# Conditioning rows of the odd token groups by one-hot products on TensorE, and half of the transposes' copies on VectorE

### What is the reference?

```python
def cond(x, subjects, weights, bias):          # weights: 8 x 32 x 32
    w = weights[subjects]
    b = bias[subjects]
    out = jnp.einsum('bct,bcd->bdt', x, w)
    return out + b[:, :, None]

x = x + moe(cond(x, subjects, weights, bias), ...)     # softmax router, top 2 of 8, plus a shared expert
x = x + ffn(adapted_linear(x, ...), ...)
```

### What does the change do?

VectorE picks the matrices of groups 0, 2, 4 and 6 only. For groups 1, 3, 5 and 7 GpSimd makes four one-hot tiles (`hot_odd`), TensorE multiplies the table with them into columns 128 to 255 of banks 4 to 7 (`odd_picked`), and VectorE copies these into `wrow` (`odd_rows`); all four groups are done at once, ahead of `condition(0)`. A new input `odd` (subjects, keys and table) is loaded ahead of x. ScalarE copies bank 6 of each group's transposes and VectorE bank 7; whoever used the pair waits for both. The products with ones that fill TensorE's early waits go from 48 to 22. The bias is now copied by ScalarE once the first of the odd products is there.

```diff
--- before.py
+++ after.py
@@ -56,6 +56,14 @@
 C_PACK = C_J + P
 C_TOKEN = C_PACK + SLOT_TILES
 C_COLS = C_TOKEN + TILES
+
+
+QUADS = 4
+ODD = BATCH // 2
+O_KEY = ODD
+O_ONE = O_KEY + QUADS
+O_TAB = O_ONE + 1
+O_COLS = O_TAB + 2 * CH
 MIDDLE = TOK // 2
 FP8_MAX = 240.0
 LAST = ((0, 2, 6), (2, 3, 4), (3, 4, 5))
@@ -65,7 +73,7 @@
     return min(2, USED_TILES - 2 * i)
 
 
-def adaln_ffn(nc, front_in, pick_in, adapters, consts, table, x, gate, sw13, sw2, rw13, rw2, l1w, scal, wgate, wlin, out, kept, slots_out):
+def adaln_ffn(nc, front_in, pick_in, odd_in, adapters, consts, table, x, gate, sw13, sw2, rw13, rw2, l1w, scal, wgate, wlin, out, kept, slots_out):
     x_t = x.rearrange("(g j p) f -> g p j f", j=GT, p=P)
     out_t = out.rearrange("(g j p) f -> g p j f", j=GT, p=P)
     kept_t = kept.rearrange("(g j p) f -> g p j f", j=GT, p=P)
@@ -107,6 +115,8 @@
         front = at("front", [P, TILES + E], I32, early)
         pick = at("pick", [E, BATCH + CH + 2], I32, early)
         hot_out = at("hot_out", [E, BATCH], F32, early)
+        odd = at("odd", [P, O_COLS], I32, early)
+        hot_odd = at("hot_odd", [P, QUADS, ODD], F32, early)
         xtr_last = at("xtr_last", [P, GT, D], F32, early)
         bias = at("bias", [P, TILES], F32, early)
         gatew = at("gatew", [P, KC, E], F32, early)
@@ -265,8 +275,8 @@
                 S[name] = sem(name)
             return S[name]
 
-        for name in ("ids_in front_in pick_in table_in const_in shapes_in gate_in sw_in hot_ready rows_ready c_link c_prep out_ready bias_made bias_ready "
-                     "cond_done xt_ready T_done xtT_ready gate_spread raw_done raw_kept logit_psum "
+        for name in ("ids_in front_in pick_in table_in const_in shapes_in gate_in sw_in hot_ready odd_in odd_ready odd_picked odd_rows rows_ready c_link c_prep out_ready bias_ready "
+                     "cond_done xt_ready T_done xtT_by_act xtT_by_dve gate_spread raw_done raw_kept logit_psum "
                      "m_sub m_exp r_ob r_rank r_digits r_lanes r_places r_listed r_perm r_expert sw_hi sw_split "
                      "r_equal r_scaled xs_hi xs_split g_done u_done sil_ready h_ready hh_ready hs_split z_done z_added "
                      "rw_hi rw_split "
@@ -294,6 +304,13 @@
             return (tabr[:, :, :].unsqueeze(1).broadcast_to(shape),
                     hot[:, t0:t1, :].unsqueeze(2).broadcast_to(shape))
 
+        def wait_xT(engine, i):
+            engine.wait_ge(s("xtT_by_act"), i + 1)
+            engine.wait_ge(s("xtT_by_dve"), i + 1)
+
+        def odd_bank(r):
+            return bank[(5, 4, 6, 7)[r]][:, P:2 * P]
+
         block = ctx.enter_context(nc.Block())
 
 
@@ -301,6 +318,7 @@
         def _(sp):
             sp.dma_start(tabr[:, :, :].rearrange("p j e -> p (j e)"), table).then_inc(s("table_in"), 16)
 
+            sp.dma_start(odd[:, :], odd_in).then_inc(s("odd_in"), 16)
             sp.dma_start(xres[:, 0:2, :], x_t[0][:, 0:2, :]).then_inc(x_first[0], 16)
             sp.dma_start(cst[:, 0:C_BLK], consts[:, 0:C_BLK]).then_inc(s("shapes_in"), 16)
             def load_x(g):
@@ -382,6 +400,10 @@
             pool.wait_ge(s("pick_in"), 16)
             pool.tensor_scalar(hot_out[:, :], pick[:, 0:BATCH], pick[:, BATCH + CH:BATCH + CH + 1].bitcast(F32),
                               pick[:, BATCH + CH + 1:].bitcast(F32), ALU.is_equal, ALU.mult).then_inc(s("out_ready"), 1)
+            pool.wait_ge(s("odd_in"), 16)
+            for q in range(QUADS):
+                pool.tensor_scalar(hot_odd[:, q, :], odd[:, 0:ODD], odd[:, O_KEY + q:O_KEY + q + 1].bitcast(F32),
+                                   odd[:, O_ONE:O_ONE + 1].bitcast(F32), ALU.is_equal, ALU.mult).then_inc(s("odd_ready"), 1)
             pool.wait_ge(s("gate_in"), 32)
             pool.wait_ge(s("gate_spread"), 1)
             for m in range(HALF):
@@ -391,7 +413,7 @@
             for k in range(KC):
                 pool.tensor_copy(sw13h[:, k, :], swst[:, k * 2 * SHARED:(k + 1) * 2 * SHARED]).then_inc(s("sw_hi"), 1)
             def shared_x_hi(i):
-                pool.wait_ge(s("xtT_ready"), i * 2 + 2)
+                wait_xT(pool, i)
                 pool.tensor_copy(x_hi_of(i).rearrange("p a b -> p (a b)"), xT_of(i)[:, :, :].rearrange("p a b -> p (a b)")
                                  ).then_inc(s("xs_hi"), 1)
 
@@ -485,7 +507,7 @@
                                    bias=bias[:, i * GT + b:i * GT + b + 1]).then_inc(s("xt_ready"), 1)
 
             def shared_x_hi(i):
-                act.wait_ge(s("xtT_ready"), i * 2 + 2)
+                wait_xT(act, i)
                 act.wait_ge(s("xs_hi"), i)
                 if i >= 2:
                     act.wait_ge(s("u_done"), (i - 1 if i <= EARLY else i) * 3)
@@ -493,15 +515,14 @@
                                ACT.Copy).then_inc(s("xs_hi"), 1)
 
             def keep_xT(i):
-                for c in range(KC):
-                    act.wait_ge(s("T_done"), i * KC + c + 1)
-                    act.activation(xT_of(i)[:, c, :], bank[6 + c][:, :], ACT.Copy).then_inc(s("xtT_ready"), 1)
+                act.wait_ge(s("T_done"), i * KC + 1)
+                act.activation(xT_of(i)[:, 0, :], bank[6][:, :], ACT.Copy).then_inc(s("xtT_by_act"), 1)
 
             def keep_raw(h):
                 act.wait_ge(s("raw_done"), h + 1)
                 act.activation(lraw[:, h, :], bank[4 + h][:, 0:P], ACT.Copy).then_inc(s("raw_kept"), 1)
 
-            act.wait_ge(s("bias_made"), 1)
+            act.wait_ge(s("odd_picked"), 1)
             act.activation(bias[:, :], bank[5][:, 0:TILES], ACT.Copy).then_inc(s("bias_ready"), 1)
             conditioned(0)
             for g in range(1, GROUPS):
@@ -733,6 +754,17 @@
             def weigh_rows(t0, t1):
                 link(dve.tensor_tensor(prod[:, 0:t1 - t0], *picks(t0, t1), ALU.mult))
 
+            def odd_rows(r):
+                if r == 0:
+                    dve.wait_ge(s("bias_ready"), 1)
+                dve.wait_ge(s("odd_picked"), r + 1)
+                dve.tensor_copy(wrow[:, :, r * E:(r + 1) * E].rearrange("p (h two j) d -> p h two j d", two=2, j=GT)[:, :, 1],
+                                odd_bank(r).rearrange("p (d h j) -> p h j d", d=E, j=GT)).then_inc(s("odd_rows"), 1)
+
+            def keep_xT(i):
+                dve.wait_ge(s("T_done"), i * KC + 2)
+                dve.tensor_copy(xT_of(i)[:, 1, :], bank[7][:, :]).then_inc(s("xtT_by_dve"), 1)
+
             def add_rows(t0, t1):
                 dve.tensor_reduce(wrow[:, t0:t1, :].rearrange("p t j -> p (t j)"),
                                   prod[:, 0:t1 - t0].rearrange("p t j e -> p (t j) e"), AX.X, ALU.add
@@ -765,12 +797,25 @@
                                       sw2h[:, :, :].bitcast(F32).rearrange("p a b -> p (a b)"), ALU.subtract
                                       ).then_inc(s("sw_split"), 1)
 
-            for i in range(1, GROUPS):
-                weigh_rows(i * GT, (i + 1) * GT)
-                add_rows(i * GT, (i + 1) * GT)
+            for r in range(BPT):
+                odd_rows(r)
+            weigh_rows(2 * GT, 3 * GT)
+            add_rows(2 * GT, 3 * GT)
+            weigh_rows(4 * GT, 5 * GT)
+            keep_xT(0)
+            add_rows(4 * GT, 5 * GT)
+            keep_xT(1)
+            keep_xT(2)
+            weigh_rows(6 * GT, 7 * GT)
+            keep_xT(3)
+            add_rows(6 * GT, 7 * GT)
+            keep_xT(4)
             shared_weight_lo(0)
+            keep_xT(5)
             shared_weight_lo(1)
+            keep_xT(6)
             shared_x_lo(0)
+            keep_xT(7)
             shared_weight_lo(2)
             dve.wait_ge(s("shapes_in"), 16)
             dve.wait_ge(s("const_in"), 16)
@@ -1189,7 +1234,10 @@
                 return pe.matmul(dst, ah, bh, start=False, stop=last, skip_group_check=True)
 
             def condition(i):
-                pe.wait_ge(s("rows_ready"), i + 1)
+                if i % 2 == 0:
+                    pe.wait_ge(s("rows_ready"), i // 2 + 1)
+                elif i == 1:
+                    pe.wait_ge(s("odd_rows"), BPT)
                 for sem_in in x_first if i == 0 else [x_in[i]]:
                     pe.wait_ge(sem_in, 16)
                 for b in range(BPT):
@@ -1203,7 +1251,7 @@
 
             def transpose_xt(i):
                 if i >= 1:
-                    pe.wait_ge(s("xtT_ready"), i * 2)
+                    wait_xT(pe, i - 1)
                 for b in range(BPT):
                     pe.wait_ge(s("xt_ready"), i * BPT + b + 1)
                     for c in range(KC):
@@ -1214,7 +1262,7 @@
 
             def router(i):
                 h, m = i // HALF, i % HALF
-                pe.wait_ge(s("xtT_ready"), i * 2 + 2)
+                wait_xT(pe, i)
                 for c in range(KC):
                     for j in range(GT):
                         ins = pe.matmul(bank[4 + h][j * COLS:(j + 1) * COLS, 0:P], gate4[:, c, m, :],
@@ -1233,15 +1281,23 @@
                 for _ in range(n):
```

(23 more changed lines are left out.)

### Where does the old version spend its time?

The page is one execution under the profiler, slowest core; times in us unless marked ns, Lnnn a source line. Parts: engine busy times, 40 slices in busy tenths (PEclk is TensorE's granted clock), DMA queues, the critical chain, the costliest instruction groups (busy, mean ns, idle before and its releaser), DMA issues.

```text
span 413.5 us, 8684 instructions
## 1 busy us (share of the span) xinstructions
PE 401.6 (97%) x2947; PEld 333.0 (81%) x2947; DVE 316.1 (76%) x733; ACT 250.4 (61%) x552; POOL 191.3 (46%) x194
## 2 busy tenths in 40 slices
PE   6889999999999999999999999999999999999996
PEld 5557788888899999999999998885666766767664
DVE  6997999998966666666666663759798898888955
ACT  3996565476355665665665554347476494674855
POOL 3410079901764544544544203756575585665020
PEclk9999999999999999999999999999999999999999
DMA  7999200000356546556555522321132232322122
GB/s 245 373 378 373 91 0 2 1 2 0 105 178 185 159 146 182 160 150 162 175 156 167 139 78 76 89 78 46 57 90 89 76 117 93 101 89 65 52 78 77
DMA packets 37291, 50.44 MB, mean 122 GB/s; under 512 B 4505, under 2 KB 30497, under 8 KB 37249
## 3 DMA queue, kind: packets, MB, share of 16 engines
q1 hardware_dynamic: 29904, 31.76, 22.5%
q0 software_dynamic: 6480, 17.70, 15.9%
q10 hardware_dynamic: 864, 0.43, 0.4%
HBM read 32.18 MB, written 17.69 MB: 121 GB/s over the span
## 4 chain that ended last, share of the span: by engine, by line
PE 83%; DVE 12%; ACT 2%; issue 1%; DMA 1%; DVEq 0%; ACTq 0%
PE bank L1187 18%; PE bank L1189 17%; PE bank L1188 17%; PE bank L1462 12%; PE bank L1477 6%; PE bank L1351 4%; DVE prod L734 3%; DVE wrow L737 2%; PE bank L1390 2%; PE bank L1389 2%; PE bank L1371 2%; PE bank L1428 1%; DVE hsl L804 1%; DVE hsf L797 1%; PE bank L1372 1%
## 5 line engine op out<-in xcount | busy, mean ns | idle before, releaser
L418 POOL DMA_INDIRECT xg<-kept,perm x71 | 68.6, 967 | 80.8 <-PE bank L1351 49.8
L1462 PE MATMUL bank<-h,wg 128*128 128x512 fp8e4 x256 | 65.1, 379 | 0.0
L425 POOL DMA_INDIRECT ga<-slots_out,slot x32 | 32.9, 1027 | 37.1 <-SPq L357 21.2
L1005 DVE TENSOR_TENSOR hrl<-bank,hrh 128x256 fp32r<-128x256 f32 (+1 forms) x36 | 15.1, 421 | 44.3 <-ACT hrh L603 44.3
L1187 PE MATMUL bank<-w13h,xgl 128*128 x142 | 48.9, 344 | 0.1
L1189 PE MATMUL bank<-w13h,xgh 128*128 x142 | 45.5, 320 | 0.0
L1188 PE MATMUL bank<-w13l,xgh 128*128 x142 | 45.5, 320 | 0.0
L407 POOL TENSOR_SCALAR places<-cst,placef 128x72 f16<-128x72 f32 x28 | 27.9, 1016 | 32.6 <-DVE placef L892 32.6
L662 ACT ACTIVATE gel<-bank 128x512 bf16<-128x512 f32 x64 | 38.6, 603 | 6.3 <-PE bank L1462 3.2
L613 ACT ACTIVATE yr<-bank 128x512 f32<-128x512 f32 (+1 forms) x36 | 21.3, 592 | 31.9 <-PE bank L1390 31.9
L425 POOL DMA_INDIRECT gb<-slots_out,slot x32 | 35.7, 1117 | 9.8 <-issue 9.8
(11 more groups left out here) (199 smaller groups left out, 1158.4 us busy)
## 6 DMA issues: line engine op xcount, KB each, us to landing
slots_out<-yr SPq DMA_DIRECT2D x35, 256.0 KB, 2.1
xres<-in_x SPq DMA_DIRECT2D x7, 512.0 KB, 9.1
kept<-xtr SPq DMA_DIRECT2D x7, 512.0 KB, 9.1
out_x<-fin SPq DMA_DIRECT2D x6, 512.0 KB, 2.9
w13raw<-in_rw SPq DMA_DIRECT2D x8, 352.0 KB, 5.1
w2raw<-in_rw SPq DMA_DIRECT2D x8, 256.0 KB, 6.4
wgst<-in_wgate SPq DMA_DIRECT2D x16, 128.0 KB
xg<-kept,perm POOLq DMA_INDIRECT x71
```

The costliest lines, as they stand in the source:

```text
L418: pool.indirect_dma_start(out=xg[i % GATHERS][:, j, :], out_offset=None, in_=kept, in_offset=bass.IndirectOffsetOnAxis(perm[:, 2 * i + j:2 ...
L425: pool.indirect_dma_start(out=buf[:, g % 2, j, :], out_offset=None, in_=slots_out, in_offset=bass.IndirectOffsetOnAxis(slot[:, k, g * GT + ...
L1462: ins = pe.matmul(bank[bk][:, :], wg8[:, kk, half, c * P:(c + 1) * P], h8[:, k, kk, :], start=(kk == 0), stop=(kk == KC - 1))
```

### How fast was the old version?

| | us |
|---|---|
| median of 3 runs | 415.89 (415.78 to 416.31) |
| the profiled execution | 415.35 |
| its span in the profile | 413.5 |
| PE busy | 401.6 (97%) |
| PEld busy (weight loads) | 333.0 (81%) |
| DVE busy (VectorE) | 316.1 (76%) |
| ACT busy (ScalarE) | 250.4 (61%) |
| POOL busy (GpSimd) | 191.3 (46%) |

### What happened to the run time?

The edit cost 1.8% of the run time.

| | before | after |
|---|---|---|
| median | 415.95 us (415.78 to 416.31, 4 runs) | 423.49 us (422.28 to 423.88, 4 runs) |
| profiled execution | 415.35 us | 423.88 us |
| its span | 413.5 us | 422.1 us |
| PE busy | 401.6 us | 406.5 us |
| DVE busy | 316.1 us | 312.7 us |

The ratio is 1.0175 (95% interval 1.0152 to 1.0198): the kernel is 7.5 us slower. It is slower as forecast, and by nearly six times as much as the 1.3 us of the forecast.

A forecast was written before the change was run, and what follows sets the result against it. ScalarE, VectorE and TensorE, almost equally full in the first 25 us, bound the stage; VectorE's 2.6 us chain delay, less 0.8 for the earlier shared expert and 0.5 slack, made 1.3 us slower: 417.2 us, range 415.2 to 419.2.

The forecast's parts named there:

- the late start: Conditioning stage: the first group starts about 1 us later, its products standing behind four one-hot tiles of GpSimd.
- VectorE's copy behind the last group's transposes: Start of the shared expert: VectorE's copy of the last group's bank delays the chain behind it by 2.6 us.
- The idle time ahead of the copy: VectorE stands still some 2.5 us before copying the last group's bank, waiting for TensorE's first shared-expert part and transposes.
- The pace of a group: Conditioning stage, first 25 us: time per token group falls from 2.5 to about 2.3 us.
- The start of the shared expert: End of the conditioning stage: shared expert starts at about 27.7 instead of 28.46 us, 0.8 us won.
- The slack later on: After the shared expert's start: later slack takes 0.5 us off the 2.6 us delay of VectorE's chain.

### Why was the prediction right in its direction and far off in its size?

**What decided.** The change costs 7.5 us, and it does so by where it put work, not by how much there is. About 2.6 us of it are one 0.7 us copy on VectorE: with the last group's copy given back to ScalarE the kernel was 4.97 us behind the kernel before instead of 7.54. The picks by products on TensorE are worth 4.6 us: so much was left with all copies given back to ScalarE. (The 0.3 us between the two and 7.5 are within the noise.) Of the 4.6 us 2.0 are the late start and what it brought with it: with group 0 conditioned ahead of the products for the odd groups as well, 2.65 us were left. The rest fits what the trace shows of TensorE, slow early products and gaps in its instruction stream; that split was not measured by a run of its own.

**VectorE's copy behind the last group's transposes: right.** The prediction put the delay of VectorE's chain at 2.6 us against the start of the shared expert. The first low half of the hidden products came 9.47 us behind that start instead of 6.75, 2.7 more, and giving the copy back won 2.6 us by the medians, 2.25 us in the trace. The idle time ahead of the copy was 2.68 us for 2.5 forecast. VectorE runs in order, and the copy stands in its program ahead of work that was ready, while TensorE gets to those transposes only after the first part of the shared expert.

**The pace of a group: right only where nothing else holds it.** 2.3 us were forecast and 2.26 came, against 2.5 before. But of the six steps from the first group's transposes to the seventh's only three went at that pace, and the six together took 17.24 us instead of 15.58.

**The start of the shared expert: wrong, and this is the step that failed.** It was to come 0.8 us earlier, at 27.7 us; it came 4.4 us later, at 32.86 instead of 28.46. The 0.8 us did not follow from its own terms either: six steps at 0.2 us less make 1.2, and 1 us of late start leaves 0.2. Three terms of it were too small or missing:

- The late start was taken as 1 us and was 3.06 us (ScalarE's first conditioned tile at 9.90 instead of 6.84 us). GpSimd's first one-hot took 1.88 instead of 0.81 us, the four new ones 2.47 us behind it, and the products for the odd groups and the bias copy came on top. I had counted the four at about the price of one.
- The gaps in TensorE's stream were not in the sum at all. The transposes follow each other at 2.26 us, except for the first step (2.99 us, with slow products) and two steps of 3.52 (20.03 to 23.55) and 3.95 us (25.81 to 29.76), and these two lost 2.95 us to the pace. With 54 more products put ahead, TensorE stood at the same places of its stream (behind matmul 346 and 471 for 344 and 469) and once more 125 matmuls earlier. All 14 gaps in the kernel after and its six variants ended 2.3 to 2.6 us after a 16 KB packet of the kind "instruction" had begun, and with the loads of two experts' weights moved out of the way the second packet came sooner and its gap vanished. So here TensorE waited for its instructions. The kernel before has the same packets at 18.53 and 24.65 us and gets to these places 2.6 and 3.3 us later, without a visible gap; the kernel after gets there 1.3 and about 1 us behind its packets. What was won in pace was paid back there. The Trainium skill says in "Runtime: NRT & Kernel Launch", section "Instruction fetch mechanics", that the instruction memory is refilled in blocks of 256 instructions, and that crossing a block is mostly hidden. The distance of 250 recorded instructions agrees with the block; that the crossing is hidden the trace does not bear out here, with gaps of up to 1.69 us while the transfers were full.
- Slow products early on were not in the sum. The conditioning products took 625 ns on average at 8.7 to 10.4 us, where 386 is their duration before, and the transposes of group 0 took 1.97 instead of 1.09 us. TensorE was idle for most of 3.5 to 7.8 us, since the products with ones were fewer and those for the odd groups waited for GpSimd. With 54 products with ones more the durations were 385 ns and 1.09 us again; what the slowness alone cost no run told. "TensorE: Matmul & The Clock Gate" of the Trainium skill, section "What's actually happening", names 1.2 GHz as the idle and 2.4 GHz as the busy level. The slow and restored durations agree with a change of level, while the profile's granted clock reads 1.00 in the slow stretch and fell in this stage only with the added products (0.68 and 0.75 behind a gap of 1.69 us).

**The slack later on: wrong.** The prediction took 0.5 us off for slack further down. The kernel is 7.12 us late at the first low half of the hidden products and 7.24 us late at the list of gathered rows 66 us later: nothing was absorbed. From there to the end of the profiled execution another 1.3 us came; its span is the longest of the four (422.1, the others 420.5 to 421.9), and this part was not looked into.

**What I should have asked.** That TensorE was 4.76 of 5 us busy was in the prediction, as a bound on the pace. The consequence for an in-order engine whose instructions have to arrive as well was not drawn, nor was the chain from GpSimd through TensorE to the bias copy added up link by link.

### What carries over to other kernels?

Before a copy goes to an engine with time to spare, look at what stands behind it in that engine's program and at when the other engine gets to what the copy waits for: here 0.7 us of work on an engine that was 76% busy cost 2.6 us. Add up a new chain ahead of the first tile link by link, with the filler of the waits that it opens; nothing later in this stage took a late start back (with all copies on ScalarE, a first tile 2.35 us earlier brought the shared expert 2.47 us earlier). Where short instructions follow each other fast and the transfers are full, count instructions too: idle time with no releaser that stays at the same count when other work is put ahead points to TensorE waiting for its stream, and the packets of the kind "instruction" in the profile's DMA view say when the block came.

### What did the runs show of the hardware that I had not expected?

- TensorE stood up to 1.69 us for its own instructions, at places 125 matmuls and 125 weight loads apart, until 2.3 to 2.6 us after a 16 KB packet of instructions had begun. With the transfers full its work resumed 6.26 to 6.30 us apart in five of the seven kernels with the change (22.93 and 29.19 in the kernel after). It is no fixed period: with all copies on ScalarE and group 0 ahead it was 5.48 us, and the first two gaps with 54 more products were 7.21 us apart.
- More products to keep TensorE busy cured the slow products and won nothing (8.14 us behind for 7.54): they brought TensorE to one more block edge too soon, at 12.9 us, 0.8 us after its packet (12.09) instead of 4.2 us after it (12.65 and 16.9), and the gap there was followed by a lower granted clock.
- The same GpSimd one-hot of 8x128 took 0.81 us in the kernel before and 1.84 to 1.89 in all seven kernels with the change, at the same moment. VectorE's 1.23 us multiplication of two SBUF operands (1.32 before) began 0.06 us behind it in the kernel after and 0.19 us in the kernel before. The Trainium skill ("SBUF — State Buffer", section "Who interferes with whom") says that such an instruction contends with a GpSimd instruction that reads SBUF, that the pair of ports is locked exclusively, and that the order of issue decides who blocks. The extra 1.07 us would fit a block, but the GpSimd instruction starts first in both traces, and no run here tells this cause from others.
